# Gated block over 32 sequences on one core: x kept in SBUF, separate output and FFN banks, and a new order of loads, projections and steps

**Trace summary.** One profiled execution on the slowest core, in us unless ns is written; L12 is line 12 of the kernel. 1 busy time (PEld: TensorE's weight loads), 2 busy tenths in 40 slices (PEclk: granted clock), 3 DMA queues, 4 the chain that ended last, 5 costly groups with the idle time before them and its releaser, 6 DMA issues. The chain is left out here.

```text
span 300.2 us, 7639 instructions
## 1 busy us (share of the span) xinstructions
PE 236.8 (79%) x2870; PEld 192.2 (64%) x2870; DVE 173.6 (58%) x448; ACT 94.3 (31%) x184; POOL 137.1 (46%) x304
## 2 busy tenths in 40 slices
PE   2256573984986999989999969998999699885672
PEld 2245353773864887878778758777787477763542
DVE  1537851443561867666766745766657257874541
ACT  2322330452332444434443322343432232320110
POOL 3485840422252566455555545555343035356451
PEclk9855888998897999999999998999999899999576
DMA  6621678386787698877977797679566856516111
GB/s 175 179 87 31 150 193 210 82 208 179 217 192 216 151 264 212 217 220 201 258 213 212 200 247 207 174 220 239 146 183 179 206 140 208 157 56 198 48 35 52
DMA packets 93668, 52.28 MB, mean 174 GB/s; under 512 B 71744, under 2 KB 89536, under 8 KB 93632
## 3 DMA queue, kind: packets, MB, share of 16 engines
q1 hardware_dynamic: 43712, 39.21, 45.2%
q10 hardware_dynamic: 49920, 12.59, 19.0%
HBM read 30.81 MB, written 20.97 MB: 172 GB/s over the span
## 5 line engine op out<-in xcount | busy, mean ns | idle before, releaser
L336 POOL TENSOR_SCALAR ln_c<-mv 128x1 f32<-128x1 f32 x64 | 14.5, 227 | 137.8 <-DVE mv L583 76.9
L423 ACT ACTIVATE nat<-p_proj,bias_col 128x512 f32<-128x512 f32 x48 | 33.1, 690 | 58.9 <-PE p_proj L685 58.1
L724 PE MATMUL p_of<-wo_t,attn_in 128*128 128x256 f32 x128 | 36.8, 413 | 13.1 <-DMA attn_in<-scratch_attn 10.4
L634 PE MATMUL p_score<-k_z,q_z 128*32 128x64 f32 x1024 | 37.0, 297 | 10.5 <-issue 10.5
L433 ACT ACTIVATE xc_t<-p_tr 128x512 fp32r<-128x512 f32 x32 | 19.1, 597 | 81.4 <-PE p_tr L707 81.4
L634 PEld LDWEIGHTS p_score<-k_z,q_z 128*32 128x32 f32 x1024 | 28.8, 144 | 16.5 <-issue 13.7
L338 POOL TENSOR_TENSOR ln_c<-ln_c,neg_half 128x1 f32<-128x1 f32 x64 | 36.3, 568 | 5.3
L664 PE MATMUL p_value<-v_z,probs_t 128*32 128x68 f32 x1024 | 36.2, 294 | 1.6 <-ACT probs_t L448 1.6
L576 DVE SCALAR_TENSOR_TENSOR x<-p_of,gates_t,x_res 128x256 f32<-128x256 f32 x32 | 15.5, 484 | 36.4 <-PE p_of L724 30.5
L448 ACT ACTIVATE probs_t<-p_turn,half_bias 128x256 f32<-128x256 f32 x64 | 26.9, 471 | 26.9 <-ACT nat L423 14.3
L724 PEld LDWEIGHTS p_of<-wo_t,attn_in 128*128 128x128 f32 x128 | 23.2, 202 | 17.9 <-DMA attn_in<-scratch_attn 12.1
(11 more groups left out here) (74 smaller groups left out, 361.9 us busy)
## 6 DMA issues: line engine op xcount, KB each, us to landing
x_in<-in_x SPq DMA_DIRECT2D x32, 128.0 KB, 3.1
c_in<-in_ctx SPq DMA_DIRECT2D x32, 128.0 KB, 3.0
scratch_q<-nat ACTq DMA_DIRECT2D x16, 256.0 KB, 3.8
q_z<-scratch_q SPq DMA_DIRECT2D x16, 256.0 KB, 4.0
scratch_k<-nat ACTq DMA_DIRECT2D x16, 256.0 KB, 3.8
scratch_v<-nat ACTq DMA_DIRECT2D x16, 256.0 KB, 3.2
k_z<-scratch_k SPq DMA_DIRECT2D x64, 64.0 KB, 2.3
v_z<-scratch_v SPq DMA_DIRECT2D x32, 128.0 KB, 2.7
```

Of the source, the lines that this page charges most:

```text
L423: act.activation(to, src, ACT.Identity, bias=bias_col[:, c:c + 1]).then_inc(nat_ready, 1)
L634: last = pe.matmul(cols[32 * sq:32 * sq + 32, s2, sl, :, :], q_z[:, g % 2, :, :, :].rearrange("p a i r -> p (a i) r")[:, :, r], k_z[:, g % ...
L724: last = pe.matmul(p_of[:, 0:D], attn_in[:, o // SQ % 2, kc, o % SQ * P:o % SQ * P + P], wo_t[:, kc * D:(kc + 1) * D], start=(kc == 0), st ...
```

**Timings so far.**

| | before |
|---|---|
| median of 3 runs | 297.01 us (296.98 to 301.36) |
| profiled execution | 301.96 us, span 300.2 us |
| PE busy | 236.8 us, 79% of the span |
| DVE / POOL / ACT busy | 173.6 / 137.1 / 94.3 us |
| mean granted TensorE clock | 0.912 of full speed |
| DMA | 52.28 MB, mean 174 GB/s; q1 45.2%, q10 19.0% of the 16 engines' span |

**Computes.**

```python
q = linear(layernorm(x), wq, bq); k = linear(ctx, wk, bk); v = linear(ctx, wv, bv)
# q, k, v are reshaped to (B, 128 tokens, 16 heads, 16)
scores = einsum('bhid,bhjd->bhij', q, k) / sqrt(16)
out = einsum('bhij,bhjd->bhid', softmax(scores, axis=-1), v).reshape(B, 128, 256)
x = x + tanh(g_xattn) * linear(out, fo_w, fo_b)
s = max(mean(|w|), 1e-5); w_ternary = clip(round(w / s), -1, 1)
x = x + tanh(g_ffn) * einsum('bsi,oi->bso', layernorm(x), w_ternary * s)
```

**Patch.**

- x goes into x_all, 26 slots, once. The bias is added there, and the residual, x1 and y are computed in place; the store reads from there. x_in, x_res, x1 and y are gone, and so is the second load of x. For this the tokens are mapped to groups of rows in another way (r and the rearrangements), so that an output tile is one sequence.
- x is loaded four steps ahead (before: two). Loads of the first tiles and of the weights are divided between SyncE and ScalarE; each weight has its own semaphore; its preparation and the zero fills are spread over steps 1 to 11.
- A group's chunks are projected (0, 1), (2, 3), (4,), (5,) instead of (0, 1), (2,), (3, 4), (5,); q and k are both read back one step after the k chunks, and the attention's output is read back at the head of its step.
- The output and the FFN have a bank each; the transposed probabilities and the transposed x1 share one (p_tx).
- TensorE's step is scores, values, transposition of x and ctx, of x1, output, first chunk, transposition of the probabilities, second chunk, FFN. The FFN runs in the step of its tile's x1 transposition; its residual add is first in VectorE's next step. Steps: 48 instead of 50, with one more for VectorE and SyncE.

The core of the diff:

```diff
--- before.py
+++ after.py
-LAG = dict(ln1=0, turn=1, project=5, score=9, value=10, out=15, x1t=16, ffn=17, store=18)
+LAG = dict(ln1=0, turn=1, project=5, score=9, value=10, out=15, x1t=16, ffn=16)
-CHUNKS = ((0, 1), (2,), (3, 4), (5,))
+CHUNKS = ((0, 1), (2, 3), (4,), (5,))
+AHEAD = 4
+C_AHEAD = 2
+SLOTS = 26
...
-        x_in = sb("x_in", [P, 4, D])
+        x_all = sb("x_all", [P, SLOTS, D])
         c_in = sb("c_in", [P, 4, D])
-        x_res = sb("x_res", [P, 4, D])
-        x1 = sb("x1", [P, 4, D])
-        y = sb("y", [P, 2, D])
...
-        p_turn = ps("p_turn")
+        p_tx = ps("p_tx")
         p_value = ps("p_value")
-        p_x1t = ps("p_x1t")
-        p_of = ps("p_of")
+        p_out = ps("p_out")
+        p_ffn = ps("p_ffn")
+        p_turn, p_x1t = p_tx[:, 0:256], p_tx[:, 256:512]
...
+        def tr_bank(t):
+            return p_score if t in (1, 3) else p_tr
...
         def _(sp):
             def load_x(t):
-                if t >= 4:
-                    sp.wait_ge(xn_ready, t - 3)
-                sp.dma_start(x_in[:, t % 4, :], x[t, :, :]).then_inc(x_loaded[t % 4], 16)
+                if t >= 8:
+                    sp.wait_ge(xn_ready, t - 7)
+                if t >= SLOTS:
+                    sp.wait_ge(y_stored[(t - SLOTS) % 4], 16 * ((t - SLOTS) // 4 + 1))
+                sp.dma_start(x_all[:, t % SLOTS, :], x[t, :, :]).then_inc(x_loaded[t % 8], 16)
...
+            def store(f):
+                sp.wait_ge(y_ready, f + 1)
+                sp.dma_start(out[f, :, :], x_all[:, f % SLOTS, :]).then_inc(y_stored[f % 4], 16)
+
             def step(s):
+                a = s - LAG["value"]
+                if a >= GROUP and a % GROUP == 0 and a // GROUP <= NG:
+                    read_attn(a // GROUP - 1)
+                if AHEAD <= s + AHEAD < NT:
+                    load_x(s + AHEAD)
+                if AHEAD <= s + C_AHEAD < NT:
+                    load_c(s + C_AHEAD)
+                if s == 1:
+                    load_gates()
+                    load_weight(3)
+                    load_weight(4)
+                f = at(s - 1, "ffn")
+                if f is not None:
+                    store(f)
                 n = s - LAG["project"]
-                if n >= 0 and n % GROUP == 1 and n // GROUP < NG:
+                if n >= 0 and n % GROUP == 2 and n // GROUP < NG:
                     read_q(n // GROUP)
-                if n >= 0 and n % GROUP == 3 and n // GROUP < NG:
                     read_k(n // GROUP)
                 if n >= GROUP and n % GROUP == 0 and n // GROUP <= NG:
                     read_v(n // GROUP - 1)
-                a = s - LAG["value"]
-                if a >= GROUP and a % GROUP == 0 and a // GROUP <= NG:
-                    read_attn(a // GROUP - 1)
-                if 2 <= s + 2 < NT:
-                    load_x(s + 2)
-                    load_c(s + 2)
-                o = s + 2 - LAG["out"]
-                if 0 <= o < NT:
-                    load_res(o)
-                o = at(s, "store")
-                if o is not None:
-                    sp.wait_ge(y_ready, o + 1)
-                    sp.dma_start(out_rows(out, o), y[:, o % 2, :]).then_inc(y_stored[o % 2], 16)
                 if 0 <= a < NT and a % GROUP == GROUP - 1:
                     write_attn(a // GROUP)
 
             load_x(0)
-            load_c(0)
-            load_weights(range(3), w_loaded)
+            load_weight(0)
             load_x(1)
-            load_c(1)
+            load_x(2)
+            load_c(2)
+            load_x(3)
+            load_c(3)
             load_biases()
-            load_gates()
...
         def _(act):
...
                 act.activation(to, src, ACT.Identity, bias=bias_col[:, c:c + 1]).then_inc(nat_ready, 1)
+                write_chunk(g, c)
...
+            load_c(0)
+            load_weight(1)
+            load_c(1)
+            load_weight(2)
+            act.wait_ge(dve_const, 1)
+            fill_k(0, 0)
             for s in range(STEPS):
                 step(s)
...
         def _(dve):
...
             def step(s):
+                f = at(s - 1, "ffn")
+                if f is not None:
+                    dve.wait_ge(ffn_done, f + 1)
+                    dve.scalar_tensor_tensor(out=x_all[:, f % SLOTS, :], in0=p_ffn[:, 0:D], scalar=scal[:, 4:5],
+                                             in1=x_all[:, f % SLOTS, :], op0=ALU.mult, op1=ALU.add).then_inc(y_ready, 1)
...
-                if s == 1:
-                    weights_setup()
-                if s in (4, 6):
-                    fill_v(s // 2 - 2)
-                if s == 5:
+                if s in (2, 3):
+                    weight_lo(0, (s - 2,))
+                if s == 4:
+                    small_constants()
+                if s in (5, 6):
+                    weight_lo(s - 4, range(KC))
+                if s == 6:
+                    fill_v(0, 1)
+                    ones_v(0)
+                    order_wo()
+                if s == 8:
                     ternary_weights()
...
         def _(pe):
...
-                            r = 32 * sl + 16 * s2 + 4 * sq + u
+                            r = 16 * sq + 8 * sl + 4 * s2 + u
...
-            def turn_probs(e):
+            def turn_probs(s, e):
                 pe.wait_ge(shift_done, e + 1)
                 if e >= 1:
                     pe.wait_ge(exp_done, 2 * e)
                 else:
-                    pe.wait_ge(w_ready, 3 * KC + 1)
+                    pe.wait_ge(w_hi, 4)
+                if begun(s, "x1t") > 0:
+                    pe.wait_ge(x1_lo, begun(s, "x1t"))
...
+                o = at(s, "x1t")
+                if o is not None:
+                    pe.wait_ge(x1n_ready, o + 1)
+                    if o >= 1:
+                        pe.wait_ge(x1_lo, o)
+                    if begun(s - 1, "score") > 0:
+                        pe.wait_ge(exp_done, 2 * begun(s - 1, "score"))
+                    for kc in range(KC):
+                        last = pe.transpose(p_x1t[:, kc * L:(kc + 1) * L], x1n[:, o % 2, kc * P:kc * P + P], ident[:, :])
+                    last.then_inc(x1_turned, 1)
+                o = at(s, "out")
+                if o is not None:
+                    g, q = o // GROUP, o % GROUP
+                    if q == 0:
+                        pe.wait_ge(attn_loaded[g % 2], 16 * KC * (g // 2 + 1))
+                    if o >= 1:
+                        pe.wait_ge(x1_ready, o)
+                    for kc in range(KC):
+                        last = pe.matmul(p_out[:, 0:D], attn_in[:, g % 2, kc, q * P:q * P + P],
+                                         wo_t[:, kc * D:(kc + 1) * D], start=(kc == 0), stop=(kc == KC - 1))
+                    last.then_inc(out_done, 1)
                 n = at(s, "project")
                 chunks = () if n is None else CHUNKS[n % GROUP]
                 for c in chunks[:1]:
                     project(n // GROUP, c)
                 if e is not None:
-                    turn_probs(e)
-                o = at(s, "out")
-                if o is not None:
-                    if o % SQ == 0:
-                        pe.wait_ge(attn_loaded[o // SQ % 2], 16 * KC * (o // SQ // 2 + 1))
-                    if o >= 1:
-                        pe.wait_ge(x1_ready, o)
-                    if o >= 3:
-                        pe.wait_ge(y_ready, o - 2)
-                    for kc in range(KC):
-                        last = pe.matmul(p_of[:, 0:D], attn_in[:, o // SQ % 2, kc, o % SQ * P:o % SQ * P + P],
-                                         wo_t[:, kc * D:(kc + 1) * D], start=(kc == 0), stop=(kc == KC - 1))
-                    last.then_inc(out_done, 1)
+                    turn_probs(s, e)
                 for c in chunks[1:]:
                     project(n // GROUP, c)
-                o = at(s, "x1t")
...
-                o = at(s, "ffn")
-                if o is not None:
-                    pe.wait_ge(x1_lo, o + 1)
-                    if o >= 1:
-                        pe.wait_ge(y_ready, o)
-                    pe.wait_ge(x1_ready, min(o + 3, NT))
+                f = at(s, "ffn")
+                if f is not None:
+                    pe.wait_ge(x1_lo, f + 1)
+                    if f >= 1:
+                        pe.wait_ge(y_ready, f)
```

More of the change, by code:

```diff
@@ L168, in gated_block @@
         wo_raw = attn_in[:, 0, 1, :].rearrange("p (c d) -> p c d", c=KC)
-        w_bank = [p_proj[0], p_proj[1], p_score, p_value, p_of]
+        w_bank = [p_value, p_out, p_ffn, p_tx, p_value]
         q_scale = float(HD) ** -0.5
+        def tr_bank(t):
+            return p_score if t in (1, 3) else p_tr
         def head_minor(w):
@@ L209, in load_c, with load_weight @@
                 sp.dma_start(c_in[:, t % 4, :], ctx[t, :, :]).then_inc(c_loaded[t % 4], 16)
-            def load_weights(these, loaded):
-                for i in these:
-                    sp.dma_start(w_raw[i], weights[i].rearrange("(c p) d -> p c d", p=P)).then_inc(loaded, 16)
+            def load_weight(i):
```

(108 more changed lines are left out.)

188 lines of the change are left out of this document (83 added, 105 removed).

**Effect.** Change in run time: -4.8%.

The kernel after takes 284.39 us (median of 4 runs, 283.29 to 285.7), the kernel before 298.15 us (median of 4) in the same comparison. The ratio is 0.952, with a 95% interval of 0.943 to 0.962: 13.8 us less. The profiled executions were 301.96 us before and 284.23 us after, so the two traces differ by more, 17.8 us of span (300.2 to 282.4), than the medians do. Executions of one kernel differ by up to 3%, and the ratios go by those within 1.5% of the kernel's fastest.

The account below looks back on a forecast made before the run. The prediction took a chain to bound the start, TensorE the middle and a tile-to-tile chain the last group. It summed 297 - 12 - 8 - 1 = 276 us, between 265 and 288.

Parts of the forecast that it names:

- reading the attention's output at the head of its step returns 9.3 us: Middle: TensorE's 9.3 us of waiting for the attention's output from DRAM can go; part of 8 us net.
- the first scores come 12 us sooner, all on the path: Start: first projection at about 17 us instead of 25.9, first scores at about 38 us, 12 us saved.
- bank step: Middle: the FFN's 6.3 us of waiting for x1 in the shared bank can go; part of 8 us net.
- a tile of the last group stays near 4.5 us, 1 us saved at the end: End: the chain stays near 4.5 us a tile; two steps fewer save little, net 1 us.
- 4.2 MB of loads vanish: Middle: 4.2 MB of loads also go, with no time of their own; part of 8 us net.
- strongest counter-case: Every step: TensorE held until GpSimd's second layer norm, 0.8 us in 32 steps, 26 us, ending at 302; slower by over 2%: 0.04.

**Why the prediction was right in its total, and where its terms were off.**

The forecast was 276 us, between 265 and 288, as the sum of 12 us saved before the first scores, 8 in the middle and 1 at the end. It measured 284.4 us: 13.8 us less than the kernel before, where 21 were forecast.

**The main cause of the gain is the new division of a group's chunks, with q and k read back together.** The second k chunk is now projected in the second of the group's four steps instead of the third. In the kernel before with this part alone the median fell from 298.7 to 289.9 us, with all four executions below all seven of the kernel before. In the kernel after with this part alone undone it was 292.9 us instead of 284.4; by the ratios to the kernel before beside each (0.975 and 0.952) that is 6.9 us. The forecast named this part only among the reasons for an earlier start, where it is worth 2.2 us, and put nothing on it in the middle. The traces of all eight kernels, by the starts of the groups' first scores, in us:

| kernel | start to first scores | to the second group's | second to eighth group's | to the end |
|---|---|---|---|---|
| before | 49.8 | 25.1 | 173.3 | 52.0 |
| before, attention's read at the head of its step | 49.0 | 24.9 | 167.9 | 52.8 |
| before, new chunk division | 47.6 | 24.7 | 162.2 | 53.7 |
| after, old chunk division | 37.6 | 26.6 | 167.8 | 58.9 |
| after | 35.3 | 30.2 | 158.2 | 58.7 |
| after, old loads | 40.1 | 29.8 | 158.3 | 58.6 |
| after, output ahead of x1's transposition at the end | 36.1 | 30.6 | 159.3 | 56.7 |
| after, x loaded twice | 35.8 | 31.0 | 161.3 | 59.1 |

Each row is one execution. That of the kernel before was 3.8 us over its median, so the differences to the first row may be too large, in sum by about that much.

Two trips through DRAM stand behind it. One is that of the attention's output, and it shows in SyncE's own waits. The kernel before:

```profile
SPq L244 <- DMA scratch_q<-nat: 48.8, 8, 10.8
```

The kernel after:

```profile
SPq L280 <- DMA scratch_attn<-attn_t: 23.8, 8, 4.1
...
SPq L245 <- DMA scratch_q<-nat: 4.7, 2, 2.7
```

SyncE issues its loads in order. Before, it came to the q read when that chunk's write to DRAM had not begun or only just begun, and stood there eight times, 48.8 us in all; behind it in the same step stood the read of the attention's output. In one group SyncE was free at 108.7 us, ScalarE issued the write of the second q chunk at 109.03, q was read at 113.06 and the attention's output at 114.22, 6.1 us after its own write. In the six groups with a q read ahead of it this distance was 6.1 to 7.8 us, and in the last two groups, where no q read stands ahead, 3.5 and 2.6. In the kernel after it was 2.6 to 4.6 us in all eight. The Trainium skill's page "DMA: Bandwidth & Descriptors", section "Anatomy of one DMA — SWDGE (gpsimd) path", says, in its account of transfers that GpSimd issues, that DMA engines do not wait on semaphores, and that the wait happens on the issuing sequencer before dispatch. For SyncE's transfers the trace agrees: the attention's read is issued late where a waiting q read stands ahead of it (6.1 to 7.8 us) and not where none does (3.5 and 2.6 us).

The other trip is k's. Its last chunk was projected in the third of the four steps and had a single step for write, eight read issues and landing. It now has two. The reads of q are issued about 10 us ahead of k's in the kernel before (84.66 and 94.49 us in one group), so it is k that the scores wait for. TensorE's wait ahead of the scores over the whole span shows what that is worth: 10.5 us before and 1.7 with the new division alone; 4.8 us in the kernel after and 19.6 with the division undone. In that last kernel the attention's read still stood at the head of its step and TensorE had no wait for it, so there the whole loss is k's.

**The step "reading the attention's output at the head of its step returns 9.3 us" failed.** With that read alone moved, the kernel before took 296.1 instead of 298.7 us, 2.6 us less (1.6 to 5.6 by the interval of the ratio). The wait of TensorE for the output fell from 10.4 to 1.2 us over the whole span, but its wait ahead of the scores of groups three to eight, for k, rose from 0.8 to 7.4 us. While k has one step for its trip, TensorE arrives at the scores before k does as soon as it no longer waits for the attention's output.

The forecast had booked the middle's gain on the read's place and the banks, and sized it at 8 us. From the second to the eighth group's first scores the traces give 15.2 us (173.3 to 158.2), up to 3.8 of which can come from the kernel before's longer execution. With the new division alone the stretch is 162.2 us. What the other parts add lies between 0.9 and 4.1 us, as the four kernels that have them and the division took 158.2 to 161.3; that is about the spread of single executions. The bank step did what was forecast to its wait: the FFN waited 9.5 us for VectorE in the kernel before with the division alone and 0.9 us in the kernel after. But the values' wait for the exponentials grew from 1.7 to 6.6 us between the same two. No run separates the order of TensorE's step from the bank.

**The step "the first scores come 12 us sooner, all on the path" was near in size and failed in its second half.** They came 14.45 us sooner (49.78 to 35.33 us). By the second group's first scores 5.10 us of that were given back, and 9.35 stayed (74.92 to 65.57). In this stretch TensorE was idle 9.3 us instead of 5.2. Most of the 4.1 us more is a new wait, of the first values for v's trip through DRAM:

```profile
45.05 1.13 PE L699 MATMUL p_value<-v_z,probs_t 128*32 128x68 f32 x32 [3.12 <-DMA v_z<-scratch_v]
```

And one wait kept its size though its old cause was gone. The second group's k was read late, at 59.63 us, because SyncE waited for ScalarE to finish the zero fill of k_z that the change had put into step 11:

```profile
SPq L253 <- ACT k_z L394: 11.0, 1, 11.0
```

TensorE stood 4.4 us ahead of the second group's scores, as long as the kernel before stood there for k's trip (4.4); with the new division alone in the kernel before, without this fill, the trace shows no wait there. That an earlier fill would return the 4.4 us was not tried.

Of the 14.5 us the loads are 4.7: with their old order and lead in the kernel after the first scores came at 40.1 instead of 35.3 us, and the first projection at 23.5 instead of 18.2, though the times, 287.6 and 284.4 us, overlap. The chunk division is 2.2 us, done alone or undone alone. If these add up, the other 7.5 us lie in the spread weight preparation, the zero fills and what else changed, which no run takes apart. The forecast put TensorE's 7.6 us before the transposition at 17.7 us down to tile 2's late x. The trace of the kernel before shows VectorE waiting for the FFN's weight instead, and going on to tile 2's statistics with no wait for x:

```profile
14.53 0.59 DVE L493 COPY attn_in<-attn_t 128x512 f32<-128x512 f32 x1 [3.06 <-DMA attn_in<-in_L_ffn_weight]
15.04 0.42 DVE L539 BATCH_NORM_STATS2 stats<-x_in 128x6 f32<-128x256 f32 x1
```

So the preparation of the weights held the start as well as the order of the loads.

**The step "a tile of the last group stays near 4.5 us, 1 us saved at the end" was wrong.** From the eighth group's first scores to the end the kernel after takes 6.7 us more (52.0 to 58.7). The forecast's chain from tile to tile was transposition, two copies, residual add, statistics and GpSimd. In the trace the copies are not in it, and the output projection is, because TensorE now issues it behind x1's transposition, which waits for GpSimd. The chain of waits of the kernel after shows it (start us, us, what):

```profile
271.49 0.69 PE p_tx L753 x2
272.18 1.72 PE p_out L763 x4
273.90 0.02 issue
273.92 0.50 DVE x_all L610
274.42 0.02 issue
274.44 0.44 DVE stats L615
...
277.13 0.46 PE p_tx L753 x2
```

From one transposition to the next it is 5.64 us. Between 250 and 260 us TensorE is busy 5.9 us of 10, and its granted clock is 0.57 on average, near the lower of its two levels (1.2 and 2.4 GHz):

```profile
250.00:260.00 10.00, 5.88 (x20) 4.54 (x20) 3.78 (x10) 0.77 (x2) 4.14 (x9) 0.57 0.31 79
```

At the low clock the four matmuls of an output take 1.91 us instead of 1.03. One tile of the same group has its output at 1.03 us, and its period is 4.56 us (266.93 to 271.49):

```profile
266.93 0.44 PE L753 MATMUL p_tx<-ident,x1n 128*128 128x128 f32 x2 [2.40 <-POOL x1n L348]
267.21 1.03 PE L763 MATMUL p_out<-wo_t,attn_in 128*128 128x256 f32 x4
268.31 1.19 PE L781 MATMUL p_ffn<-wf_t,x_t 128*128 128x256 f32 x4
271.49 0.69 PE L753 MATMUL p_tx<-ident,x1n 128*128 128x128 f32 x2 [1.99 <-POOL x1n L348]
```

So the order puts the output into the chain, and the low clock nearly doubles what it costs there. With the output issued ahead of the transposition in the last steps the period at the low clock was 4.68 us, and the kernel's median was 280.0 us instead of 284.4. The trace of that kernel gives 2.0 us of the 6.7 back (58.7 to 56.7). Another part is the clock: in this stretch the kernel before was granted 0.86 and the kernel after 0.79, and the kernel before with the new chunk division, whose end is programmed as before, took 53.7 us at 0.79. About 3 us stay open. The Trainium skill's page "TensorE: Matmul & The Clock Gate", section "Part 1: The HAM clock gate", describes a clock with two rates that is set by how busy TensorE has been; the trace agrees, since the clock is at 1.00 between 110 and 145 us, where TensorE is busy all the time, and at 0.57 in this thinner stretch.

**The step "4.2 MB of loads vanish" was right about the bytes and worth nothing that could be measured.** With x loaded twice again, 52.3 MB instead of 48.1, three executions of the kernel after took 281.0, 282.5 and 288.9 us, around its 284.4.

**The forecast's strongest counter-case,** TensorE held in every step by GpSimd's second layer norm, did not come about in the middle: between 50 and 241 us TensorE's matmuls have no wait at that transposition in the list of waits. It came about at the end, in the last seven tiles:

```profile
PE p_tx L753 <- POOL x1n L348: 14.5, 7, 2.4
```

So in the traces the terms were -9.35 for the start as far as it stayed, -15.2 for the middle and +6.7 for the end, instead of -12, -8 and -1. That the total fell inside the range is partly luck: the middle gave 7.2 us more than forecast, for a reason that the forecast had not booked, and the end 7.7 us less. The sum of the traces is -17.8 us; the medians moved by 13.8, because the profiled execution of the kernel before was 3.8 us over its median.

**What to carry to other kernels.**

Where one queue issues all reads in order, count for each read how long its producer's write has been under way when the queue comes to it: a read that comes too early holds back all that are ready behind it. Moving one read forward may only uncover the next wait, as it did here for k. Give each trip through DRAM as many steps as write, issue and landing need; in this kernel that counted and 4.2 MB of bytes did not. In the drain of a pipeline look at the order inside a step again: an independent matmul queued behind one that waits becomes a link of the chain, at a clock that has fallen.

**What the runs showed of the hardware.**

- Executions of the same program varied by up to 2.8% (with the old loads 284.13 to 291.82 us, with x loaded twice 281.02 to 288.85), and one of 1015.91 us stood far outside. With so much spread, 4 runs can't resolve an effect of 4 us in the total. The start of an early stage in the trace is steadier: three kernels with the same loads and division had their first scores at 35.3, 35.8 and 36.1 us, but the eighth group's at 223.7, 228.0 and 226.0.
- 4.2 MB more of DMA, 182 GB/s on average instead of 170, cost no time outside that spread.
- Four matmuls of an output projection took 1.03 us at the full granted clock and 1.91 us at the low one, in the same group of the same execution.
